# Sums over W's rows on VectorE ahead of the column matmuls, and W1's norm among the early score groups

**Trace summary.** The page is one execution under the profiler, slowest core; times in us unless marked ns, Lnnn a source line. Parts: engine busy times, 40 slices in busy tenths (PEclk is TensorE's granted clock), DMA queues, the critical chain, the costliest instruction groups (busy, mean ns, idle before and its releaser), DMA issues. The chain is left out here.

```text
span 2657.7 us, 50466 instructions
## 1 busy us (share of the span) xinstructions
PE 2570.9 (97%) x19070; PEld 1394.5 (52%) x19070; DVE 1914.1 (72%) x4279; ACT 1403.1 (53%) x2355; POOL 666.6 (25%) x1310
## 2 busy tenths in 40 slices
PE   8769999999999999999999999999999999999999
PEld 5634555545555555555555555554555555455555
DVE  4677868777685877768677786867768687776862
ACT  5374654637455473645547365563736546274551
POOL 2232221313222131322313122131322213132220
PEclk9569999999999999999999999999999999999999
DMA  5313131131313113131321313122131311313110
GB/s 178 92 45 76 45 76 42 43 80 34 92 33 87 34 45 84 37 86 35 74 51 45 84 37 84 37 63 62 41 80 45 76 45 46 76 33 91 25 41 17
DMA packets 310915, 159.56 MB, mean 60 GB/s; under 512 B 188304, under 2 KB 280464, under 8 KB 310160
## 3 DMA queue, kind: packets, MB, share of 16 engines
q1 hardware_dynamic: 308544, 155.28, 24.8%
q10 hardware_dynamic: 2128, 1.06, 0.2%
HBM read 46.69 MB, written 16.78 MB: 24 GB/s over the span
## 5 line engine op out<-in xcount | busy, mean ns | idle before, releaser
L689 ACT ACTIVATE probs<-trans,small 128x512 f32<-128x512 f32 (+1 forms) x704 | 518.3, 738 | 324.7 <-PE trans L815 310.1
L942 PE MATMUL dense<-w_hi,g_all 128*128 128x512 f16 x2048 | 643.4, 379 | 0.0
L1144 DVE TENSOR_TENSOR pt_lo<-probs,pt_hi 128x512 f16<-128x512 f32 (+1 forms) x704 | 468.7, 666 | 230.3 <-PE value L1024 182.7
L531 POOL TENSOR_SCALAR_AFFINE_SELECT probs<-probs 128x128 f32<-128x128 f32 (+2 forms) x704 | 302.9, 431 | 1024.3 <-ACT probs L689 1022.5
L924 PE MATMUL dense<-h_all,w_hi 128*128 128x512 f16 x1800 | 535.2, 379 | 0.0
L619 ACT ACTIVATE pt_hi<-probs 128x512 f16<-128x512 f32 (+1 forms) x704 | 409.2, 581 | 43.3 <-POOL probs L531 43.2
L679 ACT ACTIVATE probs<-dense,b,small 128x512 f32<-128x512 f32 x225 | 174.8, 777 | 444.1 <-PE dense L924 443.9
L942 PE MATMUL dense<-w_lo,g_all 128*128 128x512 f16 x1024 | 387.8, 379 | 0.0
L1281 DVE CUSTOM_DVE_ANT_0 score<-score,mask_wide 128x512 f32<-128x512 f32 (+1 forms) x512 | 317.7, 631 | 40.2 <-PE score L994 37.8
L924 PE MATMUL dense<-h_all,w_lo 128*128 128x512 f16 x900 | 340.8, 379 | 0.0
L942 PEld LDWEIGHTS dense<-w_hi,g_all 128*128 128x128 f16 x2048 | 196.2, 97 | 195.8
(11 more groups left out here) (190 smaller groups left out, 3909.2 us busy)
## 6 DMA issues: line engine op xcount, KB each, us to landing
stacks<-g_all SPq DMA_DIRECT2D x360, 128.0 KB, 2.4
xn<-in_x SPq DMA_DIRECT2D x64, 256.0 KB, 2.9
out<-att SPq DMA_DIRECT2D x64, 256.0 KB, 2.2
base<-in_x SPq DMA_DIRECT2D x60, 256.0 KB, 2.9
g_all<-in_L_cond_W SPq DMA_DIRECT2D x4, 2048.0 KB, 10.6
stacks<-w_hi SPq DMA_DIRECT2D x24, 128.0 KB, 2.4
stacks<-max_rows SPq DMA_DIRECT2D x128, 4.0 KB, 1.9
h_all<-row_parts SPq DMA_TRANSPOSE x96, 3.1
```

The lines of the kernel that those rows point to most:

```text
L531: pool.affine_select(out=own, in_=own, compare_op=ALU.is_ge, fill=0.0, base=0, pattern=[[0, heads], [1, P]], channel_multiplier=-1).then_i ...
L689: act.activation(probs[:, g % 3, 0:width], trans_ps[g % 2][:, 0:width], ACT.Exp, bias=log_p, scale=exp_scale).then_inc(exp_done, 1)
L942: mm = pe.matmul(ff_bank(t)[:], gsrc[:, j, t * P:(t + 1) * P], wsrc[:, j], start=(n == 0), stop=(n == F_MMS - 1))
L1144: dve.tensor_tensor(pt_lo[:, g % 2, 0:width], probs[:, g % 3, 0:width], pt_hi[:, g % 3, 0:width], ALU.subtract).then_inc(p_low, 1)
```

**Starting point.**

| | before |
|---|---|
| median of three runs | 2659.62 us |
| the profiled execution's own time | 2659.43 us |
| its span in the trace | 2657.7 us |
| TensorE (PE) busy | 2570.9 us, 97% |
| VectorE (DVE) busy | 1914.1 us, 72% |
| ScalarE (ACT) busy | 1403.1 us, 53% |
| GpSimd (POOL) busy | 666.6 us, 25% |

**Task.**

```python
h = layernorm(x, gamma1, beta1)
Q, K, V = heads(h @ Wq + bq), heads(h @ Wk + bk), heads(h @ Wv + bv)
scores = where(causal, Q @ K.T / sqrt(32), -inf)
x1 = x + merge(softmax(scores) @ V) @ Wo + bo
h2 = layernorm(x1, gamma2, beta2)
x2 = x1 + gelu(h2 @ W1 + b1) @ W2 + b2
out = x + g[:, None, None] * (x2 - x)
```

**Patch.** beta times the rows of Wq, Wk, Wv is summed over the four k tiles on VectorE (`weight_sum`), and one column matmul with a column of ones is left per 128 results. The same goes for W1 (`w1_sum`), in eight operations over 128x1024 during item 0's projection, with the 16 column matmuls in early groups 0 to 3. W1's norm moves from step 0 to early group 4, its halves from steps 2 to 5 into early groups (ScalarE's between its rows of z). The first two row tiles of item 1's x are loaded before the stacks, and row tile 0 of them is normed in the projection.

```diff
-STAT_1 = 0
-SPLIT_1 = {STAT_1 + 2 + n: k for n, k in enumerate(QUARTERS)}
+W1_SUMS = {1: (0, 2), 2: (0, 3), 3: (0, 0), 5: (0, 1), 6: (1, 2), 7: (1, 3), 8: (1, 0), 9: (1, 1)}
+W1_BIAS, STAT_1 = {0: range(0, 4), 1: range(4, 8), 2: range(8, 12), 3: range(12, 16)}, 4
+SPLIT_1 = {8: 2, 10: 3, 12: 0, 14: 1}
-SQUARE_1 = {5: 2, 7: 3, 9: 0, 11: 1}
+SQUARE_1 = {5: 2, 6: 3, 8: 0, 9: 1}
...
             for t in range(TT):
+                if t == 2:
+                    split_high_1(QUARTERS[0])
+                if t == 3:
+                    for k in QUARTERS[1:]:
+                        split_high_1(k)
                 z_rows_high(0, t)
...
                     for j in range(FJ):
                         ahead(i, j, first)
-                        last = beta_2(ff_ps, j)
-                    last.then_inc(biased, 1)
+                        for b in W1_BIAS.get(j, ()):
+                            pe.wait_ge(w1_summed, DK + DK * (b // (FJ // 2)))
+                            last = pe.matmul(ff_ps[:, b:b + 1], w1_sums[:, b * P:(b + 1) * P], ones[:, 0:1],
+                                             start=True, stop=True, skip_group_check=True)
+                            if b == FJ - 1:
+                                last.then_inc(biased, 1)
+                        if j == STAT_1 + 1:
+                            ff_setup(4)
...
-            item_0_rows((0, 1))
-            pe.wait_ge(cols_in, 16 * COLS)
+            item_0_rows(range(TT))
             for m in range(3):
-                pe.wait_ge(w_in[m], 16)
+                pe.wait_ge(weight_summed, m + 1)
                 for n in range(DK):
-                    for k in range(DK):
-                        last = pe.matmul(value_ps[0][:, m * DK + n:m * DK + n + 1],
-                                         qkvo_stage[:, m, k, n * P:(n + 1) * P], bet1[:, k:k + 1],
-                                         start=(k == 0), stop=(k == DK - 1))
-                if m == 0:
-                    item_0_rows((2, 3))
+                    last = pe.matmul(value_ps[0][:, m * DK + n:m * DK + n + 1], qkv_sums[:, m, n * P:(n + 1) * P],
+                                     ones[:, 0:1], start=True, stop=True, skip_group_check=True)
...
+            def weight_sum(m):
+
+                dve.wait_ge(w_in[m], 16)
+                link(dve.tensor_scalar(qkv_sums[:, m], qkvo_stage[:, m, 0], bet1[:, 0:1], None, ALU.mult))
+                for k in range(1, DK - 1):
+                    link(dve.scalar_tensor_tensor(qkv_sums[:, m], qkvo_stage[:, m, k], bet1[:, k:k + 1],
+                                                  qkv_sums[:, m], ALU.mult, ALU.add))
+                k = DK - 1
+                dve.scalar_tensor_tensor(qkv_sums[:, m], qkvo_stage[:, m, k], bet1[:, k:k + 1], qkv_sums[:, m],
+                                         ALU.mult, ALU.add).then_inc(weight_summed, 1)
+            def w1_sum(half, k):
+                cols = slice(FF // 2 * half, FF // 2 * (half + 1))
...
+                dve.wait_ge(w1_summed, n)
+                dve.scalar_tensor_tensor(w1_sums[:, cols], w1_stage[:, k, cols], bet2[:, k:k + 1], w1_sums[:, cols],
+                                         ALU.mult, ALU.add).then_inc(w1_summed, 1)
...
                     unit_low(i, j)
                     if not first:
                         tail_step(i, j)
-                        z_rows(i, Z_TAIL_STATS.get(j), Z_TAIL_NORM.get(j))
+                    if first and j in W1_SUMS:
+                        w1_sum(*W1_SUMS[j])
+                    z_rows(i, Z_TAIL_STATS.get(j), Z_TAIL_NORM.get(j))
...
                     for j in range(FJ):
                         reads(i, j)
                         z_low(i, j)
                         z_rows(i, Z_STATS.get(j), Z_NORM.get(j))
+                        w1_setup(j)
...
+                if t:
+                    dve.wait_ge(cols_in, 16 * COLS)
+                    weight_sum(0)
                 for u in (t, t + 1):
                     dve.wait_ge(side_high, u + 1)
                     low_of("z", u, trans_ps[u % 2])
+            weight_sum(1)
+            weight_sum(2)
```

More of the change, by code:

```diff
@@ L244, in build @@
         ones = w2_lo[:, FJ - 1, C // 2:].bitcast(F32)
+        qkv_sums = w1_lo[:].rearrange("p k n -> p (k n)").bitcast(F32)[:, 0:3 * C].rearrange("p (m c) -> p m c", m=3)
+        w1_sums = w2_lo[:, 0:FF // C * 2].rearrange("p j c -> p (j c)").bitcast(F32)
         bv_wide = att[:].rearrange("p (k n) -> p k n", k=DK)
@@ L284, in build @@
         biased = sem("biased")
+        weight_summed, w1_summed = sem("weight_summed"), sem("w1_summed")
         stat_part = sem("stat_part")
@@ L456, in _ @@
             sp.dma_start(w1_stage[:, 0:DK // 2], w1_rows[:, 0:DK // 2]).then_inc(w1_in[0], 16)
-            stack_parts(0, 0)
-            stack_parts(0, 1)
             for t in range(2):
@@ L461, in _ @@
                 sp.dma_start(xn[:, t], x_rows[1, t]).then_inc(x_in[t], 16)
+            stack_parts(0, 0)
+            stack_parts(0, 1)
             steps(0, True)
@@ L537, in tail, with power @@
                 inverse_std(TT + 2 * TT * i, 1)
+            def power(k):
+                pool.wait_ge(stat_ready, k - 2)
+                pool.tensor_tensor(pw[:, k:k + 1], stat[:, k:k + 1], c_half[:, 0:1], ALU.pow).then_inc(powered, 1)
             def attention(i, first):
@@ L550, in attention @@
                 inverse_std(n + TT - 1, 0)
+                if first:
+                    power(4)
                 split_max(i, 1)
@@ L557, in attention @@
                         select(i, s)
[L558 to L562, removed]
+                    if first and s == STAT_2 + 1:
+                        power(5)
                     if s - 1 in W_EVAC:
@@ L690, in exps, with split_high_1 @@
                                scale=exp_scale).then_inc(exp_done, 1)
+            def split_high_1(k):
+                act.wait_ge(scaled, 3)
+                act.activation(w1_hi[:, k], w1_stage[:, k], ACT.Copy,
+                               scale=gs[:, 3, k:k + 1]).then_inc(high_split, 1)
             def square_1(k):
@@ L747, in attention @@
                     if first:
[L748 to L752, removed]
                         if s in SQUARE_2:
@@ L1027, in values, with ff_setup @@
                 last.then_inc(used, 1)
[L1029 to L1035, removed]
+            def ff_setup(k):
+                pe.wait_ge(stat_part, k - 2)
+                pe.matmul(ff_ps[:, k:k + 1], ones, stat[:, k:k + 1], start=True, stop=True,
+                          skip_group_check=True).then_inc(summed, 1)
             def attention(i, first):
                 if first:
-                    pe.wait_ge(late_in, 16 * LATE)
-                    for half in w1_in:
-                        pe.wait_ge(half, 16)
                     pe.wait_ge(qkv_low, QKV)
@@ L1059, in attention @@
                         values(i, s - 3, first)
-                    if first:
-                        ff_setup(s)
+                    if first and s == STAT_2 + 1:
+                        ff_setup(5)
             pe.wait_ge(consts_made, CONSTS)
[L1064 to L1069, removed]
             def item_0_rows(tiles):
@@ L1121, in link @@
                 dve.wait_ge(chain, steps[0])
+            def weight_sum(m):
[9 more added lines that the diff above has]
+                cols = slice(FF // 2 * half, FF // 2 * (half + 1))
+                n = DK * half + QUARTERS.index(k)
+                if n == 0:
+                    dve.wait_ge(late_in, 16 * LATE)
+                dve.wait_ge(w1_in[k // 2], 16)
+                if k == QUARTERS[0]:
+                    dve.tensor_scalar(w1_sums[:, cols], w1_stage[:, k, cols], bet2[:, k:k + 1], None,
+                                      ALU.mult).then_inc(w1_summed, 1)
+                    return
+                dve.wait_ge(w1_summed, n)
+                dve.scalar_tensor_tensor(w1_sums[:, cols], w1_stage[:, k, cols], bet2[:, k:k + 1], w1_sums[:, cols],
+                                         ALU.mult, ALU.add).then_inc(w1_summed, 1)
             def low_of(kind, n, ps):
@@ L1316, in output_rows, with w1_setup @@
                                          ALU.add).then_inc(out_ready, 1)
-            def ff_setup(s):
-                if s == STAT_1:
+            def w1_setup(j):
+                if j == STAT_1:
                     dve.wait_ge(biased, 2)
@@ L1327, in ff_setup, with stat_of, scale_of, w2_setup @@
                                              ALU.add).then_inc(stat_part, 1)
+                if j == STAT_1 + 1:
+                    stat_of(4)
+                if j == STAT_1 + 2:
+                    scale_of(4)
+                    link(dve.reciprocal(inv_s1, scale[:, 4:5]))
+                    dve.tensor_scalar(gs[:, 3], gam2[:], scale[:, 4:5], None, ALU.mult).then_inc(scaled, 1)
+                if j in SPLIT_1:
+                    k = SPLIT_1[j]
+                    dve.wait_ge(high_split, SPLITS + QUARTERS.index(k) + 1)
```

(24 more changed lines are left out.)

**Outcome.** Run time went down by 0.63%.

The changed kernel takes 2643.21 us, the median of four runs (2642.92 to 2643.90); the kernel before, run beside it, takes 2659.77 us. The ratio is 0.9937, with an interval of 0.9923 to 0.9950: 16.6 us less, where 2642 was forecast. Its profiled execution took 2643.90 us, with a span of 2642.1 us.

What follows compares the result with a forecast made beforehand. From item 1 on TensorE sets the time, unchanged, so what counts is how much earlier item 0's attention is done: 5.8 - 1 + 3 + 10 = 18 us, giving 2642 us, range 2635 to 2650.

Steps and rivals of the forecast that it cites:

- The setup: Start of the kernel, up to the norm of Wq, Wk, Wv: norm starts at 26.9 instead of 32.7 us, 5.8 us gained.
- The projection: Item 0's projection: eight added VectorE operations of about 1.3 us each mostly fit, with 1 us of stalls charged.
- The score groups: Early score groups, 74 to about 118 us: near 40 instead of 43 us, 3 us gained, now set by VectorE.
- The attention steps: First attention steps after the early score groups: they lose 11.4 us of VectorE work, counted as 10 us gained.
- The terms of 3 and 10 us: Gains forecast for the early score groups (3 us) and for the first attention steps after them (10 us).
- The sum of 18: Whole kernel: total gain forecast, 5.8 - 1 + 3 + 10 = 18 us.
- The way to the other side: VectorE delays projection 10 us, score groups take 52 us, attention steps return nothing: 13 us longer, 2673 us; slower 0.04.

**Why the prediction was right, and which of its terms were not.**

**The main cause.** Most of the 16.6 us come from the column matmuls that TensorE no longer does in item 0, where it was the engine that the others waited for: in the score groups, from 100 to 110 us, it was busy 10.00 us and VectorE 5.76. With only the sums of Wq, Wk and Wv on VectorE the kernel took 2654.16 us against 2660.05 (5.9 us less); with W1's sums there as well, but its norm and halves left in the attention steps, 2645.66 us (8.5 us less again). The move of the norm and halves into the score groups brings it to 2643.21 us. These last 2.5 us are not shown beyond the noise: the intervals of the two ratios overlap, and the traces of these two kernels differ by 2.5 us behind the groups and steps, but by 0.5 us at the last output row tile. In the traces the second part is plain: the score groups, from the first read to the first low half of the steps, take 40.0 us with W1's columns on TensorE and 28.0 us with the sums in their place and the rest of W1's work still in the steps. (The early load and norm of item 1's row tile 0 count with W1's sums; they weren't tried apart, and with them a gap ahead of the first read fell by 2.0 us.)

This split holds for the order in which the two were tried. The move with the columns left on TensorE wasn't run. As the kernel before places them it could not be: the norm needs the last column, which came in the last of the 16 groups, and VectorE waited for it:

```profile
DVE b L1321 <- PE dense L1067: 0.7, 1, 0.7
```

**The setup** was forecast as 5.8 us, from three sums of 3 us behind the last norm at 14.8 us and 1.7 us of remaining columns. It was 6.0 (the norm of Wq, Wk and Wv starts at 26.66 instead of 32.67 us), and 6.8 by the first unit of the projection, as the matmuls for Wo's bias took 5.27 us after and 6.07 before.

**The projection** is the step that failed: 1 us of stalls was charged, with about 1.3 us for each of eight operations (twice the 0.744 us of half the size, from which it was worked out, is 1.5). The lead fell from 6.8 to 3.7 us by the last unit, so it cost 3.1. Not the number of operations did it. Seven of the eight took 0.75 to 1.28 us, no more than charged; one tensor_scalar ran beside a memset of GpSimd and took 5.10 us, and TensorE waited 2.89 us behind it. With the sums spread over other units, so that this one came ahead of the memset, it took 0.74 us, the wait was gone, and the time was 2638.41 us. The prediction priced the operation by its size and never looked at what GpSimd does at that time.

**The score groups** were forecast to take 40 instead of 43 us, set by VectorE. From the first read on they took 36.8 instead of 40.0 us, with VectorE busy 9.96 of 10 us from 90 to 100 us, and TensorE 3.00. Another 2.0 us came from the gap ahead of the first read, which the prediction did not count: row tile 0 of item 1 is normed in the projection now, and the last unit is followed by the first read after 1.5 us and not 3.5.

**The attention steps** were forecast to lose 10 us. From the first low half to the third guard, which VectorE reads in step 7, they lost 11.1 us (19.3 to 8.2). But this is not what the move is worth. With W1's norm and halves put back into the steps these took 19.8 us, 11.6 more, and the groups 28.0 instead of 36.8 us, 8.8 less. The terms of 3 and 10 us are right as a sum for the kernel as it was built. Taken as causes they are the other way round in the order that was tried: removing the columns shortened the groups by 12.0 us, and the move put 8.8 us back there for 11.6 in the steps. It fills idle time of VectorE in the groups, for less than 3 us.

**After that** the prediction expected nothing, and the lead of 20.0 us at the third guard first rises to 20.6, and is then 18.4 at the last guard of item 15 and 15.6 at the last output row tile. 1.9 us of it goes in item 1's projection, where the granted clock falls (below), and 2.9 us in the last item. There TensorE waits for a load, which it does not in the kernel before:

```profile
2528.13 0.39 PE L974 MATMUL dense<-w_hi,h_all 128*128 128x512 f16 x1 [1.69 <-DMA h_all<-row_parts]
```

With the sums ahead of the memset it waits 1.60 us at the same place and the lead falls by 2.9 us too; in the two with W1's halves in the steps (with all the sums, and with those of Wq, Wk and Wv alone) there is no such wait, and the lead falls by 0.5 and 0.6 us. Whether the loss belongs to the place of W1's halves stays open, with one trace of each. The sum of 18 came near the measured time partly by luck, because errors cancelled: the lead at the third guard, behind all that was counted, was 2 us more than 18, and 4.5 us were lost after it in the profiled executions (15.6 us are left there, 16.6 by the medians).

**The way to the other side** was a VectorE that falls behind in the projection by every operation (10 us), groups of 52 us and steps that give nothing back. VectorE did become the full engine of the groups, but W1's norm and halves, about 11.4 us of work, lengthened them by only 8.8 us, to 36.8, and the steps gave back 11.6.

**What to carry to other kernels.**

A float32 column matmul costs TensorE the load of a whole tile for one column of results (W1's 128 instructions took 27.2 us, and the tile loads beside them 29.1); where TensorE is the engine that is waited for, summing the tiles on an idler engine first and leaving one column per sum can pay, and the sums go where that engine idles. When work is both replaced and moved, test the two apart: here the kernel without the move already had 14.4 us of the gain, though the profile shows the larger shortening in the stretch that the work was moved out of. And before an operation of VectorE is put into a gap, look at what GpSimd runs in it.

**What the runs showed of the hardware.**

The column matmuls cost TensorE about as much at the lower of its two clock levels as at the higher: 0.21 us per instruction at a granted clock of 1.00, and 0.20 us at 0.50, with the tile loads full or nearly so in both stretches. The first line is of Wq's, Wk's and Wv's columns alone, the second of W1's alone, in the kernel before (busy us of PE and PEld with the number of instructions; clock, DMA share, GB/s). So the half clock of the score groups didn't make these columns dearer.

```profile
20.00:30.00 10.00, 10.00 (x48) 10.00 (x49) 1.00 0.89 324
...
100.00:110.00 10.00, 8.38 (x41) 9.31 (x41) 0.50 0.24 59
```

A VectorE tensor_scalar with one float32 source and its output in on-chip memory waits for a GpSimd memset that runs beside it (5.10 us in the changed kernel and in the one with W1's halves in the steps, against 0.74 us ahead of the memset; it ended 0.55 us after the memset); a scalar_tensor_tensor with two such sources does not (1.28 us beside the memset and 1.28 without). The Trainium skill, SBUF — State Buffer, section "Who interferes with whom", says that VectorE and GpSimd share a pair of ports as an exclusive lock, which an operation of VectorE needs in its two-port modes, and that two sources contend only with a GpSimd instruction that reads this memory. By that rule the first would be held and the second not beside a memset, and the traces agree on both.

In item 1's projection the granted clock fell for a while to the lower of its two levels, 1.2 GHz, in the trace of the changed kernel, and did not in that of the kernel before. The stretches of the changed kernel, then those of the kernel before around the same work, 20.64 us later (busy us of PE, PEld, DVE, ACT, POOL; clock, DMA share, GB/s):

```profile
193.00:194.00 1.00, 0.32 (x9) 0.32 (x10) 0.83 (x2) 1.00 (x3) 1.00 (x3) 1.00 0.28 65
194.00:195.00 1.00, 0.73 (x6) 0.11 (x2) 1.00 (x2) 1.00 (x3) 1.00 (x1) 1.00 0.87 193
195.00:196.00 1.00, 0.00 (x0) 0.00 (x0) 0.96 (x5) 0.24 (x2) 0.56 (x2) 1.00 0.89 209
196.00:197.00 1.00, 0.98 (x10) 0.55 (x11) 0.97 (x4) 0.00 (x0) 0.92 (x3) 0.57 0.85 192
...
202.00:203.00 1.00, 1.00 (x3) 0.30 (x2) 0.00 (x0) 0.00 (x0) 0.00 (x0) 0.51 1.05 207
```

```profile
213.64:214.64 1.00, 0.32 (x9) 0.32 (x10) 0.83 (x2) 1.00 (x3) 1.00 (x3) 1.00 0.29 66
214.64:215.64 1.00, 0.73 (x6) 0.11 (x2) 1.00 (x2) 1.00 (x3) 1.00 (x1) 1.00 0.89 191
215.64:216.64 1.00, 0.00 (x0) 0.00 (x0) 0.96 (x5) 0.24 (x2) 0.57 (x2) 1.00 0.90 211
216.64:217.64 1.00, 0.99 (x15) 0.63 (x16) 0.97 (x4) 0.00 (x0) 0.92 (x3) 1.00 0.83 192
```

The lead fell from 20.6 to 18.7 us over it. Ahead of the fall TensorE did the same in both: 0.32, 0.73 and 0.00 us busy in the three stretches, and yet the clock fell only in the changed kernel. The variants with the sums of Wq, Wk and Wv alone, with W1's halves in the steps, and with the sums ahead of the memset show the fall too. What decides it stays open.
